# GNN and expert network in one launch: the second edge sum and the products with W2 and W3 as one stage

## The chip, the cores and the metric

One core of a Trainium2 chip runs the whole network in one launch; the other cores are idle. The time is the device time of that launch in microseconds, the median of several executions. Nothing is computed on the host but layout of the inputs (index windows, biases turned by partition).

## What is computed

`src` and `dst` are the edges of a graph on N = 6250 nodes, 106,250 of them with the self loops, sorted by target; D = 256. Cut to what matters here:

```python
def gcn_layer(h_in, W, b):
    h = h_in @ W
    msg = h[src] * (dinv[src] * dinv[dst])[:, None]
    return segment_sum(msg, dst) + h / deg[:, None] + b

h = relu(gcn_layer(layernorm(x), W1, b1))   # 256 -> 256
h = relu(gcn_layer(h, W2, b2))              # 256 -> 256
h = relu(gcn_layer(h, W3, b3))              # 256 -> 128
x = x + (h @ Wp + bp)
x = x + ffn0(layernorm(x))                  # top 2 of 8 experts, one routing for all
x = x + gat(layernorm(x))
x = x + ffn1(layernorm(x))                  # top 1 of 8 experts, 782 to 977 slots
```

The sum over edges is linear, so a layer's weight may stand before or after it.

## The kernel before

Nodes stand in 49 tiles of 128 (P). Every engine's work is written out by hand in the order in which it runs; engines meet at semaphores, and a stage (`Stage`) ends with a barrier of all engines, so nothing of a stage starts before the last instruction and the last awaited transfer of the one ahead.

**An edge sum** (`sum_edges`, run three times, with tags e1, e2, e3). The rows to be summed lie in SBUF as two fp16 halves (high and low), and in DRAM as a table. The 49 target tiles are split in two kinds. The first `dense` = 49 - `gathered` are done in blocks of `BLOCK_TILES` = 4 tiles: for each of the 49 source tiles (a step), four matmuls (two column halves k, two fp16 halves) multiply the source rows with a 128 x 512 slab of edge counts, which e1 builds and leaves in DRAM as `counts`; a slab of 7 source tiles is one load of 896 KB into a ring of three (`COUNT_RING`), issued by SP. After 49 steps `add_own` adds the tile's own rows (L976), and ScalarE copies the two sums out of PSUM (`keep_block`, L814). The sum is turned: features on partitions, 128 nodes of a tile on columns. The other `gathered` tiles (`GATHERED` = 22, 17, 9) are done by rows: 20 chunks of 128 edges a tile, each a gather of 128 rows of the table by an indirect DMA of GpSimd (L860), a 0/1 matrix made by VectorE ten chunks at a time (`mark_rows`, L885), and two matmuls 128x256 (L999); up to 16 chunks may be ahead of TensorE. The finished tile is copied (L827), transposed (L1010) and copied again (L814). The chunks are spread evenly over the steps, about one behind each step's four matmuls. In e2 that is 32 dense tiles, 8 blocks, 392 steps, and 340 chunks. In e2 all sums go to `m.agg`, 128 x 2 x 6272 fp32.

**The two products** (`project_nodes`, tag n2) follow e2 as a stage of their own, in blocks of four tiles again: TensorE multiplies `m.agg` with W2 (four fp32 matmuls 128x512, L1245, each two records in the trace) and adds b2 times the root of the degree as a matmul with one row (L1246); ScalarE rectifies both halves (L1278, `cols`); TensorE multiplies each tile with W3 (two fp32 matmuls 128x128 a tile, L1256); VectorE scales by 1/deg into `m.t3` (L1298) and keeps the largest value of each block (L1301). With the last block done, a chain over VectorE and TensorE turns the largest value into a power of two (L1305 to L1318); only then ScalarE and VectorE write the scaled high and low fp16 halves of all tiles (`t3_halves`, L1283 and L1324), and SP stores them as the table of the third sum (L1232). `m.t3` and `t3_halves` share the memory of `m.x`.

**Around them**: `update_nodes` (n1) ends ahead of e2 with a chain on VectorE (L1160 to L1179); e3 has the same form as e2 with 128 features, 40 dense tiles and 180 chunks, and reads its own rows from `t3_halves`.

## Time and profile before

| | us |
|---|---|
| median of 3 executions (lowest, highest) | 2804.76 (2802.14, 2810.26) |
| the profiled execution, by the same clock | 2801.15 |
| its span, first to last instruction | 2799.4 |
| e2: its first matmul to its last sum matmul | 843.09 to 1275.98 |
| n2: its first matmul to its last product | 1280.95 to 1378.07 |
| first matmul of e3 | 1404.54 |

The profile is one execution by the hardware profiler. Engines: PE is TensorE's matmul, PEld its weight load, DVE VectorE, ACT ScalarE, POOL GpSimd, SPq the queue from which SP issues DMAs. Matmul records overlap, since their ends are modelled; the distance from one start to the next tells what they cost. "Idle before" is how long the engine stood before a row, with what released it. All three stages above lie on the path to the end: each begins with a barrier.

### The profile page before, as it was taken

To read this page: it belongs to the slowest core of one execution; us is meant where nothing else is said; L and a number is where in the kernel's file an instruction comes from. 1 tells how busy PE (TensorE), PEld (TensorE's weight loads), DVE (VectorE), ACT (ScalarE), POOL (GpSimd) and SP (SyncE) were. 2 spreads that over 40 slices of the span, in tenths; PEclk is the share of its full clock that TensorE was granted. 3 is DMA by queue.
4 is the path that set the end of the run, shared out by engine and by line. 5 is a ranking of instruction groups with operands and counts; after the bars stand their busy time and mean duration, and the time that the engine had idled before them with its cause. 6 is when DMAs were issued, how large, how long until landed. Compare 5 with 4: busy or idle time off the path is not lost. (4 is left out here: it accounts for less than half of the span.)

```text
span 2799.4 us, 41808 instructions
## 1 busy us (share of the span) xinstructions
PE 2339.0 (84%) x14233; PEld 1644.1 (59%) x14233; DVE 1560.4 (56%) x2954; ACT 1035.4 (37%) x2458; POOL 1416.4 (51%) x1553
## 2 busy tenths in 40 slices
PE   6726999999879999999799998599967440699996
PEld 5614666666645555554345552499955440599996
DVE  7797999999790111111311126455567873477776
ACT  6144555555530000001100002355538551566663
POOL 0066777777507777770076652000042756266666
PEclk9998999999989999999899999799989555799998
DMA  7056888888637676660199971100003321231310
GB/s 234 16 159 241 304 300 314 305 313 299 240 100 236 226 227 223 223 223 16 47 302 298 305 230 47 38 0 0 0 16 89 100 86 53 80 105 59 93 35 3
DMA packets 241008, 432.67 MB, mean 155 GB/s; under 512 B 40552, under 2 KB 202490, under 8 KB 235721
## 3 DMA queue, kind: packets, MB, share of 16 engines
q1 hardware_dynamic: 180106, 239.74, 26.5%
q0 software_dynamic: 53728, 125.59, 14.2%
q10 hardware_dynamic: 7008, 65.21, 6.0%
q8 instruction: 95, 1.56, 0.2%
q14 instruction: 71, 0.57, 0.1%
HBM read 325.87 MB, written 116.37 MB: 158 GB/s over the span
## 5 line engine op out<-in xcount | busy, mean ns | idle before, releaser
L860 POOL DMA_INDIRECT e_row_ring<-table,row_source x960 | 917.5, 956 | 554.4 <-issue 510.0
L964 PE MATMUL ps<-e_counts,x 128*128 128x512 f16 (+1 forms) x3920 | 1031.1, 378 | 47.1 <-DMA e_counts<-counts 44.7
L964 PEld LDWEIGHTS ps<-e_counts,x 128*128 128x128 f16 x3920 | 370.9, 98 | 245.1 <-DMA e_counts<-counts 46.5
L885 DVE TENSOR_TENSOR e_row_hot<-row_place,ps 128x1280 f16<-128x1280 f16 x96 | 142.3, 1485 | 573.7 <-PE ps L999 573.5
L804 ACT CAST e_staging<-ps 128x392 f16<-128x392 f32 x640 | 307.2, 486 | 247.0 <-PE ps L955 224.1
L999 PE MATMUL ps<-e_row_ring,e_row_hot 128*128 128x256 f16 (+1 forms) x1920 | 339.3, 265 | 8.2 <-DMA e_row_ring<-table,row_source 8.1
L898 DVE TENSOR_TENSOR e_hot_hi<-digits,ps 128x1568 f16<-128x1568 f16 x160 | 284.9, 1781 | 0.0
L999 PEld LDWEIGHTS ps<-e_row_ring,e_row_hot 128*128 128x128 f16 x1920 | 185.4, 99 | 152.0 <-DMA e_row_ring<-table,row_source 11.9
L955 PEld LDWEIGHTS ps<-e_hot_hi,e_hot_lo 128*128 128x128 f16 x1280 | 178.6, 146 | 138.3 <-ACT e_staging L804 25.8
L955 PE MATMUL ps<-e_hot_hi,e_hot_lo 128*128 128x196 f16 x1280 | 217.7, 256 | 21.3 <-DVE e_hot_hi L898 15.4
L895 DVE TENSOR_TENSOR e_hot_lo<-digits,ps 128x1024 f16<-128x1024 f16 x160 | 194.8, 1218 | 49.4 <-PE ps L955 48.3
L1742 POOL TENSOR_TENSOR x<-x,beta 128x256 f32 (+1 forms) x49 | 42.0, 895 | 315.7 <-POOLq L74 315.7
L827 ACT COPY e_row_sum<-ps 128x256 f32<-128x256 f32 (+1 forms) x48 | 17.0, 353 | 441.3 <-PE ps L999 440.4
L1540 PE MATMUL ps<-exp_w_hi,exp_hid_lo 128*128 128x256 f32 x512 | 143.4, 280 | 0.0
L1540 PE MATMUL ps<-exp_w_hi,exp_hid_hi 128*128 128x256 f32 x512 | 142.8, 279 | 0.0
L1540 PE MATMUL ps<-exp_w_lo,exp_hid_hi 128*128 128x256 f32 x512 | 142.7, 279 | 0.0
L2361 ACT ACTIVATE exp_hid<-ps,exp_b 128x466 f32<-128x466 f32 (+1 forms) x128 | 84.9, 663 | 121.9 <-PE ps L1540 120.0
L1624 ACT ACTIVATE two_hid<-ps,f_b 128x512 f32<-128x512 f32 (+1 forms) x104 | 69.0, 664 | 130.7 <-PE ps L1540 129.2
L1650 DVE TENSOR_TENSOR two_hid_lo<-two_hid,two_hid_hi 128x512 fp32r<-128x512 f32 (+1 forms) x104 | 68.6, 661 | 87.1 <-ACT two_hid_hi L1630 85.9
L2453 DVE TENSOR_TENSOR exp_hid_lo<-exp_hid,exp_hid_hi 128x466 fp32r<-128x466 f32 (+1 forms) x128 | 85.0, 664 | 51.5 <-ACT exp_hid_hi L2366 51.5
L1540 PE MATMUL ps<-f_w_hi,two_hid_lo 128*128 128x256 f32 x392 | 110.6, 282 | 0.0
L1540 PE MATMUL ps<-f_w_lo,two_hid_hi 128*128 128x256 f32 x392 | 110.3, 281 | 0.0
(405 smaller groups left out, 4466.0 us busy)
## 6 DMA issues: line engine op xcount, KB each, us to landing
e_counts<-counts SPq DMA_DIRECT2D x168, 896.0 KB
counts<-e_staging ACTq DMA_DIRECT2D x40, 1568.0 KB
exp_w<-in_ffn_w SPq DMA_DIRECT2D x16, 1024.0 KB
e_row_ring<-table,row_source POOLq DMA_INDIRECT x960
table<-x SPq DMA_DIRECT2D x98, 128.0 KB, 2.0
x<-slots SPq DMA_DIRECT2D x64, 130.0 KB, 5.1
heads_table<-proj_out SPq DMA_DIRECT2D x49, 130.0 KB, 2.5
x<-in_x SPq DMA_DIRECT2D x1, 6144.0 KB
```

What stands on the lines that cost most here:

```text
L804: nc.scalar.copy(staging[:, t % STAGING, :, at * cell:(at + 1) * cell] .rearrange("p h (g d) -> p h g d", g=2), pair_ps(n).rearrange("p (g ...
L860: nc.gpsimd.indirect_dma_start(out=row_ring[:, x % (row_groups * G), :], out_offset=None, in_=table[:, :], in_offset=bass.IndirectOffsetOn ...
L885: nc.vector.tensor_tensor(row_hot[:, n % 2, :, :], m.row_place[:, listed(n // 2), first:first + half_tile].unsqueeze(2) .to_broadcast([P, ...
L895: nc.vector.tensor_tensor(hot_lo[:, i % HOT_SETS, :, :], m.digits[:, 0, at].unsqueeze(1).to_broadcast([P, P, HOT_SET]), scale_ps(P).unsque ...
L898: nc.vector.tensor_tensor(hot_hi[:, i % HOT_SETS, :, :], m.digits[:, 1, at].unsqueeze(2).to_broadcast([P, HOT_SET, W]), scale_ps(W).unsque ...
L955: mm = nc.tensor.matmul(pair_ps(n)[:, side * W:(side + 1) * W], hot_lo[:, i % HOT_SETS, :, j], hot_hi[:, i % HOT_SETS, j, :], start=True, ...
L964: mm = nc.tensor.matmul(block_ps(b, k), own[:, h, half_of(k, half)], ring[:, n % S, 0:tiles_of(b), h % L, :], start=(h == 0 and half == 0) ...
L999: mm = nc.tensor.matmul(row_ps(i), row_hot[:, x // half_tile % 2, c % half_tile, :], row_ring[:, x % (row_groups * G), half * width:(half ...
L1540: last = nc.tensor.matmul(out, left[i], right[j], start=start and n == 0, stop=stop and n == 2, skip_group_check=True)
L1624: nc.scalar.activation(hid[:, f % HID_RING, 0:width], m.ps[:, f % 4, 0:width], ACT.Gelu, bias=m.f0_b1[:, f // (F // 2), f % (F // 2):f % ( ...
L2361: nc.scalar.activation(hid[:, f % HID_RING, 0:width], m.ps[:, f % 4, 0:width], ACT.Relu, bias=b1[:, p, f:f + 1]).then_inc(relu_done, 1)
L2453: nc.vector.tensor_tensor(hid_lo[:, f, 0:width], hid[:, f % HID_RING, 0:width], hid_hi[:, f, 0:width].bitcast(F32), ALU.subtract).then_inc ...
```

## The change

`sum_edges("e2")` and `project_nodes` give way to `sum_and_project`, one stage. The edge sum in it is written as before, with these differences:

- **Units.** A finished block of dense tiles, or four finished tiles of the rows, is a unit. Each of the 13 units (7 of four dense tiles, one of three, 4 of four row tiles, one of two) has its products with W2 at two steps, k = 0 and two steps later k = 1, and those with W3 two steps after that, in between the matmuls of the sum. The sums stand in two buffers of four tiles (`sums`), no more in `m.agg`.
- **Bias.** b2 times the root is no matmul any more: VectorE adds it as it takes the product out of PSUM (`add_bias`), for which the root of all 6272 nodes stands on all 128 partitions: a DMA broadcast at the stage's start, 128 rows of 24.5 KB from one row of DRAM, into the first half of the memory of `m.agg`. ScalarE rectifies in place (`rectify`).
- **Scale.** The power of two is no longer taken from the largest value. It comes from a bound, 2^14 times the largest column sum of |W3|, made at the stage's start, times 1/deg of each row. So ScalarE writes the high half straight out of PSUM behind each unit's W3 product (`high_rows`), VectorE the low half (`low_rows`), and SP stores the unit between its loads. `t3_halves` lies in the second half of `m.agg`'s memory.
- **Split.** `GATHERED` is (22, 18, 9): in this stage 18 tiles by rows and 31 dense, so the last block has three tiles (matmuls 128x384), and 360 chunks are spread over 380 of the 392 steps (`ROWS_EARLY` = 12). The row sums use one PSUM bank instead of two.

```diff
-GATHERED = (22, 17, 9)
+GATHERED = (22, 18, 9)
+ROWS_EARLY = 12
...
+def sum_and_project(nc, m, a, tag, table, counts, gathered, table3, root_row):
...
+    for at, kind, tiles in ready:
+        u, start = len(units), max(at + 1, free)
+        units.append((kind, tiles))
+        products_at[start], products_at[start + 2], projects_at[start + 4] = (u, 0), (u, 1), u
+        free = start + 7
...
+            sp.dma_start(root, root_row.partition_broadcast(P)).then_inc(root_landed, 16)
+            sp.dma_start(m.wp[:], a["gnn_wp"]).then_inc(last_landed, 16)
+            sp.dma_start(m.bp[:], a["gnn_bp"].partition_broadcast(P)).then_inc(last_landed, 16)
...
+                def rectify(u, k):
+                    act.wait_ge(biased, u * DK + k + 1)
+                    width = len(units[u][1]) * P
+                    nc.scalar.activation(cols[:, k, 0:width], cols[:, k, 0:width], ACT.Relu).then_inc(rectified, 1)
...
+                def add_bias(u, k):
...
+                    dve.wait_ge(multiplied, u * DK + k + 1)
+                    if u:
+                        dve.wait_ge(projected, u)
+                    nc.vector.scalar_tensor_tensor(cols[:, k, 0:width], root[:, tiles[0] * P:tiles[0] * P + width],
+                                                   b2_col[:, k:k + 1], product_ps(k, width), ALU.mult,
+                                                   ALU.add).then_inc(biased, 1)
...
+            dve.wait_ge(row_scale_made, 1)
+            dve.wait_ge(root_landed, 16)
+            branch(dve, in_groups, anywhere)
...
+                def multiply_unit(u, k):
...
+                    if kind == "block":
+                        pe.wait_ge(block_kept, (tiles[0] // Q + 1) * DK)
+                    else:
+                        pe.wait_ge(turned_kept, tiles[-1] - dense + 1)
+                    if u:
+                        pe.wait_ge(low_kept, done_before[u])
+                    for i in range(DK):
+                        last = nc.tensor.matmul(product_ps(k, width), m.w2[:, i, k * P:(k + 1) * P],
+                                                sums[kind][:, i, 0:width], start=(i == 0), stop=(i == DK - 1))
+                    last.then_inc(multiplied, 1)
...
-            sum_edges(nc, m, "e2", table[1], counts, GATHERED[1])
             m.wp, m.bp = gb("wp", [P, D]), gb("bp", [P, D])
-            project_nodes(nc, m, a, "n2", table3, root_row)
+            sum_and_project(nc, m, a, "e2", table[1], counts, GATHERED[1], table3, root_row)
             sum_edges(nc, m, "e3", table3, counts, GATHERED[2], root_row=root_row)
```

Three places of the order. **SP at the start of the stage.** Before, this is e2, with L784 the loads of the counts:

```order
L1192 DMA table<-x 128x512 x49
L71 UNCONDITIONAL_BRANCH
L769 UNCONDITIONAL_BRANCH
L715 TENSOR_LOAD astray_flag
L715 ISA x2
L716 COMPARE_AND_BRANCH
L784 DMA e_counts<-counts 128x4x896 x56
```

And now, where `agg<-root_row` is the broadcast of the root, and `table<-agg` stores a unit:

```order
L1193 DMA table<-x 128x512 x49
L72 UNCONDITIONAL_BRANCH
L1306 UNCONDITIONAL_BRANCH
L1308 DMA agg<-root_row 128x6272
L1309 DMA wp<-in_gnn_wp 128x256
L1310 DMA bp<-in_gnn_bp 128x256
L1276 TENSOR_LOAD astray_flag
L1276 ISA x2
L1277 COMPARE_AND_BRANCH
L1328 DMA e_counts<-counts 128x4x896 x12
L1317 DMA table<-agg 128x4x256
```

Three loads have moved ahead of the counts, and the first of them is 3.2 MB. **TensorE at the end of the first block.** Before (L976 are the own rows, L964 the next block's steps, L999 the chunks):

```order
L964 MATMUL ps<-e_counts,x 128x512 x4
L999 MATMUL ps<-e_row_ring,e_row_hot 128x256 x2
L976 MATMUL ps<-ident_h,x 128x128 x16
L964 MATMUL ps<-e_counts,x 128x512 x8
L999 MATMUL ps<-e_row_ring,e_row_hot 128x256 x2
```

Now (L1547 own rows, L1538 steps, L1566 chunks, L1590 the products with W2, L1598 those with W3):

```order
L1547 MATMUL ps<-ident_h,x 128x128 x16
L1538 MATMUL ps<-e_counts,x 128x512 x4
L1566 MATMUL ps<-e_row_ring,e_row_hot 128x256 x2
L1538 MATMUL ps<-e_counts,x 128x512 x4
L1566 MATMUL ps<-e_row_ring,e_row_hot 128x256 x2
L1590 MATMUL ps<-e_block_sums,w 128x512 x2
L1538 MATMUL ps<-e_counts,x 128x512 x4
L1566 MATMUL ps<-e_row_ring,e_row_hot 128x256 x2
L1538 MATMUL ps<-e_counts,x 128x512 x4
L1566 MATMUL ps<-e_row_ring,e_row_hot 128x256 x2
L1590 MATMUL ps<-e_block_sums,w 128x512 x2
```

Each half of the W2 product is put behind two steps, and the W3 product stands two further steps on. **TensorE at the end of the stage.** Before, the end of n2 (L1267 and L1269 belong to the chain that makes the scale):

```order
L1245 MATMUL ps<-agg,w 128x128 x2
L1246 MATMUL ps<-n_root,b 128x128
L1256 MATMUL ps<-w,n_cols 128x128 x10
L1267 MATMUL ps<-ident,n_peak 1x128
L1269 MATMUL ps<-n_pair,ones 128x2
```

Now, behind the last block's steps:

```order
L1598 MATMUL ps<-w,e_cols 128x128 x4
L1538 MATMUL ps<-e_counts,x 128x384 x16
L1547 MATMUL ps<-ident_h,x 128x128 x12
L1590 MATMUL ps<-e_block_sums,w 128x384 x4
L1598 MATMUL ps<-w,e_cols 128x128 x6
```

Only the unit of the last block, three tiles, has no steps between its products; the chain for the scale is gone from here.

## Rows read from the trace of the kernel before

**Rows 1.** By stretch: length, busy PE, PEld, DVE, ACT, POOL, PEclk, DMA share, GB/s.

```profile
843.10:1276.00 432.90, 431.05 (x2444) 234.22 (x2444) 47.63 (x32) 19.80 (x47) 320.45 (x336) 0.99 0.68 218
...
1281.00:1378.00 97.00, 97.00 (x352) 47.23 (x352) 20.28 (x59) 13.47 (x26) 0.00 (x0) 0.98 0.00 1
1378.00:1404.50 26.50, 0.72 (x4) 0.37 (x3) 13.48 (x23) 6.64 (x7) 4.63 (x5) 0.60 0.61 183
838.30:843.10 4.80, 0.01 (x1) 0.01 (x1) 1.78 (x2) 0.00 (x0) 3.60 (x4) 0.50 1.01 364
```

**Rows 2.** Timeline, two steps inside e2: start, us, engine, line, operation.

```profile
1086.42 1.03 PE L964 MATMUL ps<-e_counts,x 128*128 128x512 f16 x4
1087.29 0.38 PE L999 MATMUL ps<-e_row_ring,e_row_hot 128*128 128x256 f16 x2
1087.51 1.03 PE L964 MATMUL ps<-e_counts,x 128*128 128x512 f16 x4
```

**Rows 3.** Timeline of e2: a gather of GpSimd, and a block's end.

```profile
1110.85 0.96 POOL L860 DMA_INDIRECT e_row_ring<-table,row_source  x1 [0.30 <-issue]
...
1113.51 1.06 PE L976 MATMUL ps<-ident_h,x 128*128 128x128 f16 x16
...
1114.60 1.07 ACT L814 COPY agg<-ps 128x512 f32<-128x512 f32 x2 [13.36 <-PE ps L976]
```

**Rows 4.** Timeline, TensorE in n2: W2 product, b2, W3 product, next block.

```profile
1368.71 1.98 PE L1245 MATMUL ps<-agg,w 128*128 128x512 f32 x4
...
1370.62 1.12 PE L1246 MATMUL ps<-n_root,b 1*128 1x512 f32 x2
...
1371.67 2.05 PE L1256 MATMUL ps<-w,n_cols 128*128 128x128 f32 x16
...
1373.56 0.61 PE L1245 MATMUL ps<-agg,w 128*128 128x128 f32 x4
```

**Rows 5.** Timeline around the start of e2.

```profile
834.83 0.48 DVE L1179 TENSOR_SCALAR w<-w,n_inverse 128x128 f32<-128x128 f32 x2
836.70 61.29 SPq L784 DMA_DIRECT2D e_counts<-counts  x10
...
837.33 0.95 POOL L860 DMA_INDIRECT e_row_ring<-table,row_source  x1 [85.89 <-issue]
...
843.09 3.60 PE L964 MATMUL ps<-e_counts,x 128*128 128x512 f16 x8 [8.68 <-DMA e_counts<-counts]
```

**Rows 6.** Timeline of e3's start.

```profile
1397.36 0.24 SPq L772 DMA_DIRECT2D e_root<-root_row  x1
...
1398.57 1.47 SPq L784 DMA_DIRECT2D e_counts<-counts  x3
...
1404.54 2.74 PE L964 MATMUL ps<-e_counts,x 128*128 128x512 f16 x6 [23.24 <-DMA e_counts<-counts]
```

**Rows 7.** Timeline between e2 and n2: the root's row of 24.5 KB.

```profile
1278.23 0.28 SPq L1227 DMA_DIRECT2D n_root<-root_row  x1
...
1280.95 3.68 PE L1245 MATMUL ps<-agg,w 128*128 128x512 f32 x4 [4.75 <-DMA n_root<-root_row]
```

**Rows 8.** DMA issues by line: KB each, median us to landing.

```profile
table<-x SPq DMA_DIRECT2D x98, 128.0 KB, 2.0
```

**Rows 9.** Groups by line and form: xcount, busy, mean ns, idle before.

```profile
L1278 ACT ACTIVATE n_cols<-ps 128x512 f32<-128x512 f32 x24 | 13.0, 595 | 82.5 <-PE ps L1246 82.5
...
L1148 DVE SCALAR_TENSOR_TENSOR n_w_abs<-w 128x512 f32<-128x512 f32 x1 | 0.6, 628 | 0.0
...
L1298 DVE TENSOR_SCALAR x<-ps,n_dinv_square 128x128 f32<-128x128 f32 x49 | 15.1, 345 | 79.3 <-PE ps L1256 79.0
```

**Rows 10.** The same view of e1: gathers, and VectorE beside them.

```profile
L860 POOL DMA_INDIRECT e_row_ring<-table,row_source x437 | 417.8, 956 | 144.4 <-issue 125.8 <-PE ps L999 18.6
...
L898 DVE TENSOR_TENSOR e_hot_hi<-digits,ps 128x1568 f16<-128x1568 f16 x159 | 283.1, 1781 | 0.0
L895 DVE TENSOR_TENSOR e_hot_lo<-digits,ps 128x1024 f16<-128x1024 f16 x158 | 192.4, 1218 | 49.4 <-PE ps L955 48.3
```

## What the change will do, and why

> **What bounds the kernel now.** I read the busy time by stretch first. In e2 TensorE works 431.05 of 432.90 us [rows 1]: the stage is as long as its matmuls. In n2 it works all of 97.00 us, while VectorE has 20.28 and ScalarE 13.47 us of work; between n2 and e3 it works 0.72 of 26.50 us [rows 1]. So the path is: TensorE, TensorE, and then 26.5 us in which everything but TensorE ends a stage and starts the next. The timeline gives the unit prices. Two neighbouring steps with their chunk start 1.09 us apart, of which the four 128x512 matmuls take 0.87 and the chunk's two 128x256 take 0.22 [rows 2]: 216 ns and 108 ns, so 128 columns cost 54 ns, and the weight loads are hidden. A product with W2 (one k, two fp32 matmuls 128x512) takes 1.91 us, the one-row matmul for b2 1.05 us though it does almost nothing, the W3 products of four tiles 1.89 us [rows 4].
>
> GpSimd is the second engine of e2: a gather is 0.96 us and 0.30 us pass before the next [rows 3], 1.26 us a chunk; 340 of them are 428 us beside TensorE's 433. That matters here, since the change asks for 360.
>
> **The change part by part.** Reference is the profiled execution, 2801.15 us. I compare the distance from 843.09, where e2's matmuls start [rows 5], to 1404.54, where e3's do [rows 6], 561.5 us; nothing ahead or behind changes, as e3 has the same work and only reads its own rows from another place in SBUF.
>
> *Taken away:* everything from 1275.98, the end of the last own rows, to 1404.54: 128.6 us. It holds the start of n2, its 97 us and the 26.5 us behind it.
>
> *Sum with another split.* The last block has 128 columns less in 49 steps x 4 matmuls: 196 x 54 ns = 10.6 us less. 20 chunks more are 40 matmuls at 108 ns, 4.3 us more; the 18th row tile's own rows, transposes and one dense tile's own rows less leave +0.2. Together -6.1 us.
>
> *Products inside the stage.* A full unit costs 2 x 1.91 + 1.89 = 5.7 us of TensorE [rows 4], without b2. 11 such units, and one of two tiles for 3.1 us, stand among the steps: 65.9 us. Since TensorE is full, all of it is on the path. The bounds: in the rows each wide fp32 matmul lets the next weight load show for 0.1 to 0.2 us, and next to fp16 work that may be less (60 us in all) or come at both ends (70 us).
>
> *What must hide.* Behind a W2 product VectorE adds the bias (128x512; the nearest row, a SCALAR_TENSOR_TENSOR of this size, is 628 ns) and ScalarE rectifies (595 ns) [rows 9]. With two signals that is some 1.4 us, and the next thing that needs it stands two steps on, 2.2 us. The W3 product is followed by four scaled writes of each engine, 0.35 us each by the nearest row (128x128, L1298) [rows 9], 2.8 us, and the next unit starts three steps on at the earliest, 3.2 us. If the cover were gone, a unit would cost 1.4 us more. `mark_rows` (1.49 us of VectorE, waiting for TensorE) stands in VectorE's queue between these; from the schedule's numbers none of the 34 later calls falls between a product and its bias, one falls ahead of a unit's low halves, with 40 steps to spare. ScalarE's copies of the two block sums take 1.07 us [rows 3] and the product that needs them is behind two steps. I take 1.5 us of waits for all units, 0 to 8.
>
> *Gathers.* 360 x 1.26 = 454 us from 837.3 [rows 5], ready at 1291, while TensorE's last chunk is due near 1335. Locally, 41 to 49 steps with no unit between them use a chunk each 1.12 us, so the 16 chunks of the ring shrink by at most 6. No wait.
>
> At this place the Trainium skill speaks against the change. The rows first: 437 gathers in e1 take 956 ns each, beside a VectorE that works nearly without a gap (283.1 + 192.4 us and more) [rows 10], and the same 0.96 us in e2, where VectorE is nearly idle [rows 3]. The skill's page "SBUF — State Buffer", section "SBUF: two separate sides", says that VectorE and GpSimd share one pair of ports as an exclusive lock, and that GpSimd can't write its DMA descriptors while VectorE holds it. [...] The rows show no such cost, so I put in nothing.
>
> *The start is later.* VectorE must have the root before its first `mark_rows`, and SP's queue holds 3.21 MB of root and 0.26 MB of `wp` and `bp` ahead of the first counts. The DMA engines move 364 GB/s at e2's start [rows 1], 104 of it for gathers (131 KB in 1.26 us). So 3.47 MB at 260 GB/s are 13.3 us, at the full 364 they are 9.5 us; 1.2 us come back, as the broadcast is issued ahead of the branch (1397.36 against 1398.57 in e3 [rows 6]). +8 to +12 us; I take 11. W3's column sums, the transposes of b2 and the small chain on VectorE (some 5 us) lie under that. If the broadcast moves slower, each 10% is 1 us; upper bound for the range: half the rate, +21.
>
> *The tail.* Behind the last own rows nothing covers the unit of three tiles: copies 1.0; two products at three quarters of 1.91, 2.9; bias, rectify and signals 1.2; W3 1.4; high and low halves 1.05 + 1.05; issue and landing of the store 2.4 (128 KB land in 2.0 [rows 8]); the barrier 0.9 (from VectorE's last work at 835.31 to SP's first load at 836.70 it is 1.4 with the branch [rows 5]). Then what e3 needs from SP's first issue to its first matmul, 1404.54 - 1397.36 = 7.2 us [rows 6]. Together 19.1 us.
>
> Sum: -128.6 - 6.1 + 65.9 + 1.5 + 11 + 19.1 = -37.2 us. 2801.15 - 37.2 = 2764.0. The runs before have their median 3.6 us above the profiled execution and their lowest 1.0 above it, so I forecast **2765 us**. Of the 37 us, 26 are the b2 matmuls (24 x 1.05 us and two small ones); the rest is 26.5 + 5 us of stage ends traded for a later start and a bare tail. The range of this case from the bounds: start -3/+10, products -6/+4, waits -1.5/+6.5, tail -3/+3: about 2754 to 2780.
>
> **The rivals.**
>
> A, slower: *the broadcast runs on one DMA engine.* One row of 24.5 KB goes from issue to use in 2.72 us [rows 7], 2.0 of which any transfer needs [rows 8]: 0.72 us a row. 128 rows one after another are 92 us, TensorE starts at 930 instead of 854, and the time is 2764 + 76 = 2840. It turns into a loss from a transfer of 48 us, below 67 GB/s. For it: one source row read 128 times is a form that the trace has only for far shorter rows (`bp`). Against it: loads of 128 partitions fill the engines (share 1.01) [rows 1]. The skill's page "DMA: Bandwidth & Descriptors", section "Why a DMA increments its semaphore by 16 and not by 1", has the number of engines follow from the slowest dimension of the access pattern, here 128, so all 16; by it the time is that of the sum.
>
> B, *the cover is too short.* Product, bias, rectify, W3 product don't fit in their steps, and TensorE stands 1.4 us in each of 12 units: 17 us, 2782. For it: the slack is 0.8 us, and two engines in series have never been put beside this rhythm in the trace.
>
> C, *GpSimd becomes the bound.* If the ring is not full when a unit ends, the 329 steps outside the units go at 1.26 instead of 1.12 us: 46 us at most, and with some 10 that the units' own 5.7 us give back the gain is gone: 2764 + 36 = 2800, within 0.3%. Against it the late start, in which the ring fills, and the count above, by which it never runs empty.
>
> **How the numbers follow.** Forecast 0.76, B 0.13, C 0.04, A 0.07 (with other ways to a loss of this size, all in the start). A measurement here can tell about 0.3%, 8.4 us, from no change; the forecast and B are faster by more than that: 0.89; C is the same, 0.04; A slower, 0.07. The range reaches from 2751 to 2786: it holds the forecast's bounds and B, and leaves out A and C.
>
> **What will show it.** First matmul of the merged stage near 854 (843 before), its last sum matmul near 1348, e3's first near 1367. TensorE busy over 98% between 858 and 1348, chunk and step prices as in [rows 2], W2 products 1.8 to 1.9 us. A start near 930 is A; idle time ahead of the W3 products with VectorE or ScalarE as releaser is B; waits of the chunk matmuls for the gather's DMA is C. The sum is wrong as a whole if the fp32 products cost more beside fp16 work than in a row of their own, or if the clock granted over the stage is below the 0.99 of e2.

## The result, and the profile after

| | before | changed |
|---|---|---|
| median of 4 executions (lowest, highest), us | 2804.26 (2802.14, 2810.26) | 2762.84 (2761.86, 2763.72) |
| the profiled execution, us | 2801.15 | 2763.72 |
| its span, us | 2799.4 | 2762.0 |

The ratio is 0.985, with a 95% interval of 0.9838 to 0.9863: 41.4 us faster. 2765 was forecast, in a range from 2751 to 2786.

The profiled executions are only 37.4 us apart, since they differ outside the edit too: the last instruction of n1 starts at 834.83 us before [rows 5] and at 837.28 in the changed kernel. All distances below are therefore counted from that instruction (the anchor): from it to e3's first matmul it is 569.7 us before and 528.2 us now, 41.5 us less, which is what the medians say.

First the stretches of the changed kernel, columns as in [rows 1]: the stage from its first matmul to its last own rows, then the tail up to e3's first matmul, and ahead of both the start.

```profile
857.40:1345.10 487.70, 484.89 (x2764) 275.58 (x2764) 80.76 (x104) 48.71 (x120) 330.96 (x346) 1.00 0.63 200
1345.10:1365.50 20.40, 4.49 (x22) 2.87 (x22) 5.35 (x8) 2.79 (x7) 3.93 (x5) 0.76 0.25 80
838.50:857.40 18.90, 1.65 (x6) 1.25 (x6) 5.21 (x14) 0.00 (x0) 13.39 (x14) 0.50 0.92 337
```

TensorE works 484.89 of 487.70 us, 99.4%. The DMA engines are busy for 0.92 of the start at 337 GB/s, and TensorE stands. The timeline of the start, which answers to [rows 5]:

```profile
837.28 0.48 DVE L1180 TENSOR_SCALAR w<-w,n_inverse 128x128 f32<-128x128 f32 x2
838.46 0.34 SPq L1308 DMA_DIRECT2D agg<-root_row  x1
...
839.77 0.95 POOL L1416 DMA_INDIRECT e_row_ring<-table,row_source  x1 [88.79 <-issue]
...
840.82 9.10 SPq L1328 DMA_DIRECT2D e_counts<-counts  x3
...
841.87 0.25 DVE L1524 TENSOR_SCALAR e_row_scale<-e_row_scale,t_scale 128x49 f32<-128x49 f32 x1
...
851.94 2.89 DVE L1448 TENSOR_TENSOR e_row_hot<-row_place,ps 128x1280 f16<-128x1280 f16 x2 [9.82 <-DMA agg<-root_row]
...
857.41 3.57 PE L1538 MATMUL ps<-e_counts,x 128*128 128x512 f16 x8 [16.77 <-DMA e_counts<-counts]
```

The root is there 13.5 us behind its issue (838.46 to 851.94), the first slab of counts 5.5 us later. The chain for the bound is over at 841.87 and covered. The first unit, in the timeline of TensorE, VectorE and ScalarE:

```profile
916.00 1.88 PE L1590 MATMUL ps<-e_block_sums,w 128*128 128x512 f32 x4
...
917.72 1.03 PE L1538 MATMUL ps<-e_counts,x 128*128 128x512 f16 x4
...
919.88 1.88 PE L1590 MATMUL ps<-e_block_sums,w 128*128 128x512 f32 x4
...
921.60 1.03 PE L1538 MATMUL ps<-e_counts,x 128*128 128x512 f16 x4
921.80 0.75 DVE L1460 SCALAR_TENSOR_TENSOR e_cols<-agg,e_b_col,ps 128x512 f32<-128x512 f32 x1 [3.14 <-PE ps L1590]
...
922.58 0.63 ACT L1372 ACTIVATE e_cols<-e_cols 128x512 f32<-128x512 f32 x1 [3.25 <-DVE e_cols L1460]
...
923.76 1.95 PE L1598 MATMUL ps<-w,e_cols 128*128 128x128 f32 x16
...
925.55 1.03 PE L1538 MATMUL ps<-e_counts,x 128*128 128x512 f16 x4
```

From start to start a W2 product costs 1.72 us (916.00 to 917.72), where [rows 4] have 1.91, and the W3 products 1.79 against 1.89. VectorE and ScalarE are done at 923.21, 0.55 us ahead of the W3 product. All waits of TensorE from 836 to 1368 us, by the view of waits (us in total, times, the longest):

```profile
PE ps L1538 <- DMA e_counts<-counts: 16.8, 1, 16.8
PE ps L965 <- DMA e_counts<-counts: 13.7, 1, 13.7
...
PE ps L1538 <- ACT e_block_sums L1355: 1.8, 7, 0.4
...
PE ps L1598 <- ACT e_cols L1372: 1.3, 1, 1.3
PE ps L1566 <- DMA e_row_ring<-table,row_source: 1.0, 1, 1.0
PE ps L1590 <- ACT e_block_sums L1355: 0.9, 1, 0.9
```

The first two are the start and e3's start, L1598 and L1590 the bare unit at the end; two rows left out, 2.1 and 1.8 us, stand ahead of the stage. Within the stage there are 2.8 us, and 1.8 of these are the block ends that e2 had too (1.7 there). The tail, in the timeline:

```profile
1344.29 0.83 PE L1547 MATMUL ps<-ident_h,x 128*128 128x128 f16 x12
1345.16 0.86 ACT L1355 COPY e_block_sums<-ps 128x384 f32<-128x384 f32 x2 [2.64 <-PE ps L1547]
1346.07 2.85 PE L1590 MATMUL ps<-e_block_sums,w 128*128 128x384 f32 x8 [0.95 <-ACT e_block_sums L1355]
...
1350.18 1.60 PE L1598 MATMUL ps<-w,e_cols 128*128 128x128 f32 x12 [1.26 <-ACT e_cols L1372]
...
1352.74 0.87 DVE L1467 SCALAR_TENSOR_TENSOR agg<-ps,e_row_scale,agg 128x128 f16<-128x128 f32 x3 [3.17 <-ACT agg L1377]
1359.02 0.30 SPq L773 DMA_DIRECT2D e_root<-root_row  x1
...
1365.49 1.04 PE L965 MATMUL ps<-e_counts,agg 128*128 128x512 f16 x2 [13.70 <-DMA e_counts<-counts]
```

### The profile page after: what moved, and what is told of

It is laid out like the page before. It is cut to its first block and busy times, and to the rows that moved or that the text cites. A ratio compares the mean times of both kernels' runs of the same rounds, so it can differ in the third digit from the quotient of the medians.

```text
span 2762.0 us, 41892 instructions
## 1 busy us (share of the span) xinstructions
PE 2306.8 (84%) x14224; PEld 1641.1 (59%) x14224; DVE 1567.8 (57%) x2963; ACT 1046.1 (38%) x2502; POOL 1435.4 (52%) x1573
## 5 line engine op out<-in xcount | busy, mean ns | idle before, releaser
L861 POOL DMA_INDIRECT e_row_ring<-table,row_source x620 | 592.6, 956 | 268.4 <-issue 226.1
L1416 POOL DMA_INDIRECT e_row_ring<-table,row_source x360 | 344.3, 957 | 230.9 <-issue 191.1
L965 PE MATMUL ps<-e_counts,x 128*128 128x512 f16 (+1 forms) x1372 | 400.5, 374 | 12.0 <-DMA e_counts<-counts 11.5
L1538 PE MATMUL ps<-e_counts,x 128*128 128x512 f16 (+1 forms) x1568 | 390.8, 374 | 18.6 <-DMA e_counts<-counts 16.8
L965 PE MATMUL ps<-e_counts,agg 128*128 128x512 f16 x980 | 236.1, 382 | 15.3 <-DMA e_counts<-counts 15.3
L1538 PEld LDWEIGHTS ps<-e_counts,x 128*128 128x128 f16 x1568 | 152.9, 98 | 134.3 <-DMA e_counts<-counts 17.2
L1000 PE MATMUL ps<-e_row_ring,e_row_hot 128*128 128x256 f16 (+1 forms) x1240 | 210.2, 262 | 8.2 <-DMA e_row_ring<-table,row_source 8.2
L1000 PEld LDWEIGHTS ps<-e_row_ring,e_row_hot 128*128 128x128 f16 x1240 | 119.5, 99 | 77.7 <-DMA e_row_ring<-table,row_source 10.3
L965 PEld LDWEIGHTS ps<-e_counts,x 128*128 128x128 f16 x1372 | 130.1, 98 | 22.0 <-DMA e_counts<-counts 11.9
L965 PEld LDWEIGHTS ps<-e_counts,agg 128*128 128x128 f16 x980 | 88.7, 98 | 89.5 <-DMA e_counts<-counts 16.4
L1566 PE MATMUL ps<-e_row_ring,e_row_hot 128*128 128x256 f16 x720 | 137.4, 273 | 1.0 <-DMA e_row_ring<-table,row_source 1.0
```

Of the source, the lines that this page charges most:

```text
L861: nc.gpsimd.indirect_dma_start(out=row_ring[:, x % (row_groups * G), :], out_offset=None, in_=table[:, :], in_offset=bass.IndirectOffsetOn ...
L965: mm = nc.tensor.matmul(block_ps(b, k), own[:, h, half_of(k, half)], ring[:, n % S, 0:tiles_of(b), h % L, :], start=(h == 0 and half == 0) ...
L1000: mm = nc.tensor.matmul(row_ps(i), row_hot[:, x // half_tile % 2, c % half_tile, :], row_ring[:, x % (row_groups * G), half * width:(half ...
L1416: nc.gpsimd.indirect_dma_start(out=row_ring[:, x % (row_groups * G), :], out_offset=None, in_=table[:, :], in_offset=bass.IndirectOffsetOn ...
L1538: mm = nc.tensor.matmul(block_ps(b, k), m.h[:, h, half_of(k, half)], ring[:, n % S, 0:tiles_of(b), h % L, :], start=(h == 0 and half == 0) ...
L1566: mm = nc.tensor.matmul(row_ps(), row_hot[:, x // half_tile % 2, c % half_tile, :], row_ring[:, x % (row_groups * G), half * D:(half + 1) ...
```

## The experiments

My theory after the result: TensorE's own work decides the stage; b2 was worth more than its own rows show; the broadcast of the root costs the start. The rivals: that the gain is the merging itself, the stage ends saved; and that GpSimd or the chain of VectorE and ScalarE behind a product sets the pace. All kernels stand in one table. Ratios are to the kernel before, run on the same chip in the same minutes (its medians there: 2806.5 to 2806.6 for root_late, b2_matmul, before_bound, before_no_b2, w2_twice, tight, split17 and split20, 2807.8 for the others). Where two kernels of different runs are compared, the difference of their ratios times 2805 us counts. "Start" is anchor to first matmul, "stage" first matmul to the end of the last own rows, "tail" from there to e3's first matmul, all in the profiled execution; kernels with e2 and n2 as two stages have no such stage, and their cells stay empty.

| kernel | median, us | ratio (95% interval) | start | stage | tail |
|---|---|---|---|---|---|
| changed | 2762.84 | 0.985 (0.9838 to 0.9863) | 20.1 | 487.7 | 20.4 |
| before_no_b2 | 2773.66 | 0.9886 (0.9869 to 0.9903) | 8.1 | | |
| before_bound | 2793.36 | 0.9954 (0.9938 to 0.997) | 8.1 | | |
| b2_matmul | 2784.14 | 0.9918 (0.9901 to 0.9934) | 8.7 | 516.6 | 23.0 |
| w2_twice | 2806.22 | 1.0003 (0.9993 to 1.0013) | 21.0 | 527.6 | 22.4 |
| tight | 2776.33 | 0.9897 (0.9881 to 0.9914) | 20.1 | 500.0 | 20.8 |
| split17 | 2766.23 | 0.9858 (0.9841 to 0.9874) | 20.2 | 490.8 | 22.1 |
| split19 | 2766.36 | 0.9851 (0.9832 to 0.9871) | 20.2 | 494.1 | 15.6 |
| split20 | 2780.6 | 0.9915 (0.9898 to 0.9931) | 21.1 | 508.8 | 15.3 |
| before18 | 2827.56 | 1.0079 (1.0058 to 1.01) | 8.1 | | |
| root_late | 2759.39 | 0.9834 (0.9818 to 0.985) | 7.2 | 496.8 | 22.1 |
| root_pieces | 2757.77 | 0.9829 (0.9814 to 0.9845) | 7.4 | 494.0 | 19.6 |
| rows_later | 2751.24 | 0.9802 (0.9788 to 0.9815) | 7.1 | 489.4 | 21.2 |

### What the parts are worth in the old stages

**before_no_b2**: the kernel before, without the one-row matmuls; it leaves out the bias b2.

```diff
-                        nc.tensor.matmul(product_ps(b, k), m.w2[:, i, out], m.agg[:, i, at], start=(i == 0), stop=False)
-                    last = nc.tensor.matmul(product_ps(b, k), m.b2[0:1, out], root[0:1, at], start=False, stop=True)
+                        last = nc.tensor.matmul(product_ps(b, k), m.w2[:, i, out], m.agg[:, i, at], start=(i == 0),
+                                                stop=(i == DK - 1))
```

> The kernel before without the 26 one-row matmuls that add b2 times the root (the bias of the second layer is left out). Theory: TensorE is the whole of n2, and each costs 1.05 us (24 wide ones, two of 0.4): n2 is 26 us shorter, 2778 us. Rival: part of it hides other waits of n2 (ScalarE's rectification, 1.19 us for a block, or the ring of four row tiles), and the gain is 15 us or less, 2789 us.

By its ratio 32 us less than before, 6 more than the 26 I had priced; from the anchor to e3 it is 538.3 us, 31.4 less. TensorE's timeline in n2 of this kernel shows why:

```profile
1292.26 1.95 PE L1256 MATMUL ps<-w,n_cols 128*128 128x128 f32 x16
1294.04 3.60 PE L1245 MATMUL ps<-agg,w 128*128 128x512 f32 x8
1297.48 1.95 PE L1256 MATMUL ps<-w,n_cols 128*128 128x128 f32 x16
```

Two W2 products take 3.44 us (1294.04 to 1297.48), 1.72 each, and W3 takes 1.78. Both are the prices of the merged stage: beside the one-row matmul they are 1.91 and 1.89. A full block loses 2 x (1.05 + 0.19) + 0.11 = 2.6 us, and 12 of them 31 us: all but one of the 32.

**before_bound**: the kernel before with the bound for the scale, so the halves are written block by block within n2.

```diff
+            pe.wait_ge(w3_abs_made, 1)
+            for k in range(DK):
+                last = nc.tensor.matmul(m.ps[:, 7, 0:P], m.ones[:], w3_abs[:, k, :], start=(k == 0), stop=(k == DK - 1))
+            last.then_inc(w3_summed, 1)
...
-            pe.wait_ge(peak_made, 1)
-            nc.tensor.transpose(m.ps[0:1, 0, 0:P], peak[:], m.ident[:]).then_inc(peak_turned, 1)
...
-                sp.wait_ge(low_kept, i + 1)
+                sp.wait_ge(low_kept, (i + 1) * step)
```

> The kernel before, its two stages kept, with only the scale as a bound: made at the start of n2 from the column sums of |W3|; ScalarE and VectorE write the halves of each tile straight from PSUM, and the chain and the halves at the end are gone. Theory (the 26.5 us behind n2 are 12 us of scale and halves and 14 us of store, barrier and first load): first matmul of e3 comes 14 to 15 us behind the last product instead of 26.5, the products start 1 to 2 us later for the chain at the start, 2804.3 - 11 = 2793 us. Rival (the halves per tile make ScalarE and VectorE the bound of n2, whose TensorE ring of four tiles then waits): n2 itself gets longer by 5 us or more and the gain falls below 6 us, 2798 us or more.

2793.36, and 557.0 us from the anchor to e3, 12.7 less than before: the theory. Bound and b2 together are 45 us if the two add up, the whole change is 42 by its ratio. So what is left for making one stage of two, with its new split, is about nothing: the broadcast that the bias on VectorE needs costs 12 us at the start. That share is a difference; no run made the two stages one without the other two parts.

### Prices in the merged stage

**b2_matmul**: the changed kernel with b2 as a one-row matmul again; the root is then one row, no broadcast.

```diff
+                    last = nc.tensor.matmul(product_ps(k, width), m.b2[0:1, k * P:(k + 1) * P],
+                                            root[0:1, tiles[0] * P:tiles[0] * P + width], start=False, stop=True)
...
-                    nc.vector.scalar_tensor_tensor(cols[:, k, 0:width], root[:, tiles[0] * P:tiles[0] * P + width],
-                                                   b2_col[:, k:k + 1], product_ps(k, width), ALU.mult,
-                                                   ALU.add).then_inc(biased, 1)
+                    nc.vector.tensor_copy(cols[:, k, 0:width], product_ps(k, width)).then_inc(biased, 1)
```

> The merged stage with the bias as a one-row matmul behind each W2 product, as in the kernel before; VectorE only copies the product out, and the root is loaded as one row of 24.5 KB. Theory (TensorE is the path, every matmul put into the stage lengthens it): 26 such matmuls, 22 of them 128x512 at 0.85 to 1.05 us, make the stage's body 21 to 25 us longer; the start comes 10 to 11 us earlier, as nothing large is broadcast: 2762.8 + 23 - 11 = 2775 us. Rival (the bias on VectorE saved TensorE nothing, as its time was hidden or is paid as waits): body unchanged, 2752 us.

The theory's direction held, not its size: the start is 11.4 us shorter, so the broadcast's price is shown, but the stage is 28.9 us longer. Its one-row matmuls (L1589) in the timeline:

```profile
915.80 0.59 PE L1587 MATMUL ps<-e_block_sums,w 128*128 128x512 f32 x1
916.32 1.12 PE L1589 MATMUL ps<-agg,b 1*128 1x512 f32 x2
917.37 0.82 PE L1535 MATMUL ps<-e_counts,x 128*128 128x512 f16 x3
```

1.05 us each, as in n2. With 0.09 us more for each W2 product (914.51 to 916.32 in the same unit) that is 1.14 us for each of the 23 products' worth inside the stage, 26 of the 28.9 us; 0.8 are more waits for gathers (1.8 us against 1.0), and 2 stay without a place. Net, with its later start, the bias on VectorE is worth 19 us in this stage by the ratios.

**w2_twice**: each W2 product is done twice.

```diff
-                    for i in range(DK):
+                    for again in range(2):
+                        for i in range(DK):
```

> The changed kernel with every W2 product done twice (the second overwrites the first, the output is the same). Theory (a W2 product costs 1.72 us in the trace of the changed kernel, 1.29 with three tiles, 0.87 with two, all of it on the path): 22 x 1.72 + 2 x 1.29 + 2 x 0.87 = 42 us more, 2805 us, above the kernel before. Rival (what I had put in before, 1.91 us with its exposed weight load): 46 to 47 us, 2809 us. Rival (the stage is bound by GpSimd or by the cover, so that TensorE's extra work hides in part): 35 us or less, 2798 us.

43 us more than the changed kernel by the ratios. In the profiled executions the stage is 39.9 us longer, the tail 2.0 and the start 0.9. Stage and tail give some 42 us for 11 full units and two smaller ones, the equal of 12.25 full ones or 24.5 products: 1.71 us each. TensorE's work stands on the path one to one.

**tight**: the second product and the W3 product one step apart instead of two.

```diff
-        products_at[start], products_at[start + 2], projects_at[start + 4] = (u, 0), (u, 1), u
+        products_at[start], products_at[start + 1], projects_at[start + 2] = (u, 0), (u, 1), u
```

> The changed kernel with one step instead of two between a unit's two W2 products, and one between them and its W3 product. Theory (from the product's end to the end of its rectification are 1.61 us in the trace of the changed kernel, and a step with its chunk is 1.08 us, two are 2.15 and hide it): TensorE waits 0.5 us ahead of each of 12 W3 products, 6 us more, 2769 us. Rival (there is slack elsewhere and nothing waits): 2763 us. Rival (each handover costs more than its records show): 15 us or more, 2778 us.

13 us, twice what I expected, and nearer to the second rival (15 us or more: a handover costs more than its records show). The waits with the same columns as above, over the stage and its tail:

```profile
PE ps L1598 <- ACT e_cols L1372: 9.0, 13, 2.9
```

1.3 of them are the tail's; 7.7 are new. TensorE's timeline in the first unit shows that a wait costs more than its record:

```profile
920.36 0.38 PE L1566 MATMUL ps<-e_row_ring,e_row_hot 128*128 128x256 f16 x2
921.16 2.05 PE L1598 MATMUL ps<-w,e_cols 128*128 128x128 f32 x16 [0.42 <-ACT e_cols L1372]
923.04 1.03 PE L1538 MATMUL ps<-e_counts,x 128*128 128x512 f16 x4
```

A chunk takes 0.22 us without a wait, so the delay ahead of L1598 is 0.58 us for a recorded 0.42, and the W3 products take 1.88 instead of 1.79: 0.25 us a unit on top, 3 us in all, if every unit is like this one. That leaves 1.6 of the 12.3 us by which the stage is longer, and the longest wait shows where they are (the last row is a stretch, with the columns of [rows 1]):

```profile
1311.34 1.49 DVE L1448 TENSOR_TENSOR e_row_hot<-row_place,ps 128x1280 f16<-128x1280 f16 x1 [2.71 <-PE ps L1566]
...
1314.20 3.45 PE L1598 MATMUL ps<-w,e_cols 128*128 128x128 f32 x16 [2.90 <-ACT e_cols L1372]
1317.49 0.81 PE L1538 MATMUL ps<-e_counts,x 128*128 128x384 f16 x4
...
1314.00:1318.00 4.00, 3.80 (x20) 3.60 (x21) 0.00 (x0) 0.46 (x3) 2.18 (x3) 0.60 0.38 109
```

Here a `mark_rows` of 1.49 us stands ahead of the bias, TensorE waits 2.90 us, and behind the wait the granted clock is 0.60 of the full one, a mean between its two levels, 1.2 and 2.4 GHz. So these W3 products take 3.29 us (1314.20 to 1317.49) instead of 1.88: 1.4 of the 1.6 us. One step of cover is too little for product, bias and rectification; two steps cover them with half a microsecond to spare.

### The split between dense tiles and rows

**split17**, **split19**, **split20**: `GATHERED` with 17, 19 or 20 in the middle.

```diff
-GATHERED = (22, 18, 9)
+GATHERED = (22, 17, 9)
```

> The changed kernel with 17 gathered tiles as before, so 32 dense tiles and a last block of four. Theory (TensorE is the bound, GpSimd is not): 10.6 us more for the dense columns, 4.5 less for 20 chunks, and the bare last unit of four tiles instead of three is 2 us longer: 8 us more, 2771 us. Rival (GpSimd holds the stage up at 18): the time stays or falls, 2763 us or less.

> The changed kernel with 19 tiles by rows. 17 gave 2766.2 us, 18 gave 2762.8, 20 gave 2780.6 with 16.2 us of waits for gathers. Theory, 380 gathers at 1.26 us are 479 us, about as long as TensorE's 484 less 6: the dense columns saved (6 us) are given back in part, waits for gathers 3 to 8 us, 2759 to 2766 us. Rival, the ring covers them all and the gain comes in full: 2756 to 2758 us. Second rival, the waits are already most of those of 20: over 2770 us.

> The changed kernel with 20 gathered tiles, 29 dense ones and a last block of one tile. TensorE alone would need 12 us less for the dense columns, 9 more for 40 chunks, and the bare last unit is 4 us shorter: 2756 us. Theory: GpSimd becomes the bound here, 400 gathers at 1.26 us are 504 us from 839.8 to 1344, the last chunk comes there and the rest of the steps and the last unit behind it; TensorE shows waits for the gathers of 10 us and more in the last block, whose steps are short, and the time is 2764 to 2770 us. Rival (gathers still hidden): 2756 us.

**before18**: the kernel before with 18 in that place.

> The kernel before with 18 tiles by rows instead of 17, nothing else. Theory, 18 pays only in the merged stage, where the products give GpSimd time: here 360 gathers at 1.26 us are 454 us against 427 us of matmuls, so TensorE waits for gathers, the sum ends some 17 us later, 2815 to 2824 us. Rival, TensorE stays the bound and the split gains its 6 us here too: 2798 to 2800 us.

17 costs 2 to 3 us (ratio, median) and not 8, and its interval overlaps that of 18. In its profiled execution it is 3.1 us in the stage and 1.7 in the tail. 1.3 of what is missing is that the unit of two tiles inside becomes one of one, which I had left out, and 1.0 the changed kernel's wait for a gather, which is gone; the rest stays open. 19 is level with 18 by the ratio, 0.9851 against 0.985, at the top of the 2759 to 2766 us expected. 20 costs 18 us: 2780.6, where 2764 to 2770 were expected. TensorE's waits for gathers, first in split19 and then in split20:

```profile
PE ps L1566 <- DMA e_row_ring<-table,row_source: 6.4, 3, 3.5
```

```profile
PE ps L1566 <- DMA e_row_ring<-table,row_source: 18.0, 11, 4.0
```

So the gathers become the bound between 18 and 20, and they do so in the last block: by the same view over 1320 to 1370 us, 5.6 of the 6.4 us and 13.5 of the 18.0 stand there. With two tiles or one left in the block its steps are short (four matmuls of 256 columns are 0.43 us, of 128 columns 0.22), while a gather still comes each 1.26 us. In the kernel before, GpSimd is the bound already at 18: before18 is 22 us slower than the kernel before by the ratio; its 2827.6 lies above the 2815 to 2824 expected. The sum's matmuls end 454.0 us behind their start, GpSimd issues its 360 gathers at 1.26 us each without a pause (838.73 to 1291.71), and TensorE has this wait:

```profile
PE ps L999 <- DMA e_row_ring<-table,row_source: 19.7, 20, 2.5
```

The eighteenth tile by rows, which costs 22 us there, costs nothing in the merged stage, because the products make that stage 55 us longer and so give GpSimd time. That it gains 2 to 3 us is not clear of noise.

### The start

**root_late**: the broadcast is issued behind the first three slabs of counts, and VectorE waits for it at its first bias.

```diff
-            sp.dma_start(root, root_row.partition_broadcast(P)).then_inc(root_landed, 16)
...
+                    if n == S - 1:
+                        load_root()
...
                     if u:
                         dve.wait_ge(projected, u)
+                    elif k == 0:
+                        dve.wait_ge(root_landed, 16)
...
-            dve.wait_ge(root_landed, 16)
             branch(dve, in_groups, anywhere)
```

> The broadcast of the root (3.2 MB), wp and bp are issued behind the stage's third load of counts instead of ahead of the first, and VectorE waits for the root ahead of its first bias instead of ahead of its first marks. Theory (the late start is the 3.47 MB in the queue ahead of the counts): the first matmul of the stage comes 8 to 9 us behind VectorE's last work of the stage ahead, as in the kernel before (7.8 us), not 19.6 us as in the changed kernel; all else stays, since the broadcast then moves beside 15 us of loaded slabs and is needed only at step 51: 11 us less, 2752 us. Rival (the bytes only move, and the slabs of the first block then come late): TensorE waits for the counts at the 4th or 5th slab for 5 to 10 us, and the time is 2758 to 2763 us.

The start is 12.9 us shorter, and 9.1 of that are given back in the stage. The time lies where the rival had it (2758 to 2763 us), but not for its reason: TensorE waits for the counts at the start alone. Two of its three waits for gathers stand in the first 16 us of its timeline:

```profile
846.80 0.61 PE L1572 MATMUL ps<-e_row_ring,e_row_hot 128*128 128x256 f16 x2 [1.70 <-DMA e_row_ring<-table,row_source]
...
856.32 0.39 PE L1572 MATMUL ps<-e_row_ring,e_row_hot 128*128 128x256 f16 x2 [3.46 <-DMA e_row_ring<-table,row_source]
```

There are two readings: the gathers' data are held up by 3.2 MB in one piece, or their ring, which in the changed kernel fills for 18 us before TensorE begins (839.77 to 857.41), is now short from the outset. TensorE takes the chunks in groups of four, so such a wait ends when the fourth gather of its group has landed. For the group used at 856.32 that gather is this one:

```profile
845.17 0.96 POOL L1420 DMA_INDIRECT e_row_ring<-table,row_source  x1 [0.30 <-issue]
```

It took 11.2 us from its start to its use. In before18, which has no broadcast, the twenty groups that TensorE waited for took 2.9 to 5.7 us. So the 3.46 us are held-up data.

**root_pieces**: the broadcast in seven pieces, one behind each slab from the third on (the edit is shown against root_late).

```diff
-            def load_root():
-                sp.dma_start(root, root_row.partition_broadcast(P)).then_inc(root_landed, 16)
+            def load_root(i):
+                part = slice(i * L * P, (i + 1) * L * P)
+                sp.dma_start(root[:, part], root_row[part].partition_broadcast(P)).then_inc(root_landed, 16)
```

> The broadcast of the root goes in seven pieces of 459 KB, one behind each count slab from the third on (two behind the eighth), wp and bp behind them; VectorE waits for all seven at its first bias. root_late gained 12.9 us at the start and lost 9.1 in the body, with 6.2 us of waits for gathers in the first 25 us. Theory, the loss is gathers' data held up by the 3.2 MB in one piece: the start stays near 7 us behind the anchor, the body comes back to 489 to 491 us, the time is 2753 to 2755 us. Rival, what is lost is the head start of GpSimd (20 us before the first matmul in the changed kernel, 7 here), so that the ring is short in any case: the body stays near 497 us, 2759 us. Second rival, the low clock of TensorE's first 15 us costs the rest: waits gone, yet the body 3 us too long, 2757 us.

The stage is 494.0 us, nearer to the rival's 497 than to 489 to 491, and the waits have not gone but moved:

```profile
849.09 0.39 PE L1580 MATMUL ps<-e_row_ring,e_row_hot 128*128 128x256 f16 x2 [1.66 <-DMA e_row_ring<-table,row_source]
868.78 0.39 PE L1580 MATMUL ps<-e_row_ring,e_row_hot 128*128 128x256 f16 x2 [2.21 <-DMA e_row_ring<-table,row_source]
894.33 0.39 PE L1580 MATMUL ps<-e_row_ring,e_row_hot 128*128 128x256 f16 x2 [1.55 <-DMA e_row_ring<-table,row_source]
```

The fourth gathers of these three groups started at 842.41, 862.60 and 887.83, so they took 6.7, 6.2 and 6.5 us to their use, where beside the single piece it was 11.2. b2_matmul settles how much of this is held-up data, as it starts early too and has no broadcast. There the same three groups wait, for much less, by the view of waits:

```profile
PE ps L1563 <- DMA e_row_ring<-table,row_source: 1.8, 3, 1.0
```

So 1.8 us are a short ring alone, and root_pieces has 5.4. Up to the third wait, counted from the first matmul, root_pieces is 3.4 us behind b2_matmul (50.8 against 47.4 us). 1.2 us of it are that its gathers started later against TensorE, 2.2 us that the gather took 6.5 us to its use and not 4.3. Both readings hold: the ring is short, and the pieces still hold its data up.

The stage of root_late is 2.8 us longer, though its waits for gathers are as long (6.2 against 6.5 us). Its granted clock is the difference. The same stretch, first in root_late and then in root_pieces:

```profile
855.00:860.00 5.00, 3.68 (x12) 1.62 (x13) 0.00 (x0) 0.00 (x0) 3.81 (x4) 0.68 0.98 311
```

```profile
855.00:860.00 5.00, 5.00 (x29) 2.67 (x28) 0.00 (x0) 0.00 (x0) 3.82 (x4) 1.00 0.90 312
```

Behind its wait of 3.46 us root_late takes 4.1 us for two steps and three chunks (856.32 to 860.40), which take 2.4 at the full clock. Ahead of it the clock is 0.50, 1.2 GHz, up to 850 us, where two chunks with their steps (846.80 to 850.53) take 3.7 us, and 2.2 in root_pieces (849.09 to 851.27). Together these are 3.2 us. The second rival, that the low clock of the start makes the stage of root_pieces longer, is not what is seen: of the 6.3 us by which it is longer than in the changed kernel, 5.4 are the three waits.

**rows_later**: root_pieces with the chunks beginning eight steps later.

```diff
+ROWS_LATE = 8
...
-        due = lambda n: gathered * C * min(n, steps - ROWS_EARLY) // (steps - ROWS_EARLY)
+        due = lambda n: gathered * C * min(max(n - ROWS_LATE, 0), spread) // spread
```

> root_pieces, and the chunks of the rows begin 8 steps later, so they are spread over 372 steps instead of 380. In root_pieces TensorE waited 6.5 us for gathers, 1.66, 2.21 and 1.55 of them at 849, 869 and 894 us, though the root came in small pieces. Theory, that is the missing head start: VectorE's wait for the root used to hold back the rows until 16 chunks lay in the ring. With 8 bare steps ahead (7 us, some 6 chunks) the three waits go, the body falls from 494.0 to 488 to 490 us, and the time from 2757.8 to 2752 to 2754 us. Rival, the transfers of the first 60 us hold the gathers up (274 GB/s with the root's pieces against 210 without): the waits stay, 2757 to 2759 us. Second rival, the denser chunks run the ring dry further on: new waits after 900 us, 2757 us or more.

The ratio falls from 0.9829 to 0.9802, and the two intervals overlap by a hair (0.9814 to 0.9815); the median, 2751.24, lies just under the 2752 to 2754 that I expected. The stage is back at 489.4 us. TensorE's first ten steps (839.57 to 851.05) have no wait behind the first, and over the whole stage it waits once for a gather:

```profile
839.57 11.65 PE L1554 MATMUL ps<-e_counts,x 128*128 128x512 f16 x40 [3.74 <-DMA e_counts<-counts]
```

```profile
PE ps L1582 <- DMA e_row_ring<-table,row_source: 1.3, 1, 1.3
```

The three early waits are gone though the same pieces of the root are in flight. GpSimd now waits for a free place in its ring from its seventeenth gather on, which it does nowhere before 900 us in root_pieces:

```profile
855.65 0.95 POOL L1430 DMA_INDIRECT e_row_ring<-table,row_source  x1 [0.82 <-PE ps L1582]
```

So a full ring removes the waits, those for late data among them. This version is 56.5 us faster than the kernel before in the same minutes, and beats the changed kernel: 0.9802 against 0.985 (intervals apart), 13 us, of which the distance from anchor to e3 shows 10.4 (528.2 to 517.8).

## Why the prediction was right, and where it was off

By its own terms, all as distances in the profiled executions:

| term | predicted, us | measured, us |
|---|---|---|
| start is later | +11 | +11.9 (8.3 to 20.1) |
| the stage against e2's 432.9 | +61.3 (-6.1 + 65.9 + 1.5) | +54.8 |
| from the last own rows to e3 | 19.1, where 128.6 were | 20.4 |
| sum | -37.2 | -41.5 |

- **What bounds it** held: TensorE works 99.4% of the stage, and w2_twice passes added work on one to one.
- **The price of a product failed.** The step was "a full unit costs 2 x 1.91 + 1.89 = 5.7 us ... without b2". It is 2 x 1.72 + 1.79 = 5.23. The 1.91 from [rows 4] was the distance to a one-row matmul, and I took it for a price of the W2 product alone; before_no_b2 shows 1.72 in the old stage as well. 11 x 5.23 and 2.6 for the unit of two tiles are 60.1 us, the lower bound I had named for the term, not 65.9. With it the stage adds up: 432.9 - 6.1 + 60.1 + 1.0 of waits is 487.9, and 487.7 were measured. For the same reason "26 are the b2 matmuls" was too little; they are 31 to 32.
- **Waits**: 1.5 us, to be 0 to 8; TensorE is idle for 2.8 us, against 1.85 in e2: 1.0 more. Rival B was wrong, though near: the slack was 0.55 us, not 0.8, mostly since the bias took 747 ns, not 628 (the rectification 630, not 595), and tight, which takes one step of the cover away, costs 13 us.
- **The later start**: 11.9 of 8 to 12 us. Rival A is excluded: 3.21 MB landed in 13.5 us. The Trainium skill, "DMA: Bandwidth & Descriptors", section "Why a DMA increments its semaphore by 16 and not by 1", has the engines follow from the slowest dimension; by that rule the broadcast uses all 16, and the trace agrees: the 16 engines' mean share is 0.92 at 337 GB/s, where one engine alone could add a sixteenth.
- **Gathers**: 957 ns each beside 104 VectorE instructions in the stage, 956 in e1 [rows 10], and one wait of 1.0 us in 360 chunks. It comes at 1330.82, in the last block: the count that said "no wait" took 1.12 us for every chunk, while the three-tile steps there go at 0.87 us with their chunk (1324.69 to 1325.56). Rival C was wrong for 18 tiles; split20 and before18 show it at work. By the Trainium skill, "SBUF — State Buffer", section "SBUF: two separate sides", the lock on the shared ports is for VectorE instructions in a two-port mode or with two inputs in SBUF, and the latter only against a GpSimd operation that reads SBUF. Bias and low halves each have an input in PSUM, so they are not of the second kind, and which mode they ran in no run here shows: the section speaks against the change less than the prediction has it. The trace has no cost of them, 957 ns against 956.
- **The tail**: 20.4 against 19.1. Up to VectorE's end (1353.61) it is 8.5 us, by my items 8.6. From there to SP's first load of e3 (1359.02), store and barrier, it is 5.4 where I had 2.4 + 0.9, and from that load to the first matmul 6.5 where I had 7.2.
- **The number itself** was nearer than its terms. The sum was 4.3 us too cautious, and I then added 1 us for the distance between the profiled execution and the others, which was 3.1 to the median. By luck the two misses cancel to 2.2; and within the sum a start and a tail taken 2.2 us too short hid part of the 6.5 us by which the stage was taken too long.
- **What the change is worth by part**: b2 32 us and the bound 13, both measured in the two old stages, and the rest, merging and split, about -3 by difference. That last figure holds 12 us lost to a broadcast ahead of the counts; with it out of the way and the ring given its head start (rows_later) the rest comes to about 10.

What stays open: 2 us of b2_matmul's stage, a part of why 17 tiles cost so little, and what merging is worth alone, without the bound and the new bias.

## What to carry to other kernels

Read the price of an instruction where its neighbour is the one it will have after the edit: a matmul ahead of a one-row matmul looked a tenth dearer than it is. When a stage waits at its start, ask what the wait was doing for others; here it filled GpSimd's ring and kept the gathers clear of late data, and whoever removes it has to give that head start back, by starting the ring's consumer some steps later. A split between two engines that was right for one stage is to be set anew when work joins that stage.

## What was unexpected of the hardware

- A one-row fp32 matmul of 512 columns costs 1.05 us, more than half of a product with 256 rows (1.72), and makes its neighbours dearer: 0.19 us on each W2 product and 0.11 on the W3 products of a block in n2, 0.09 on a W2 product beside fp16 work.
- VectorE's bias (128x512 fp32, one operand in PSUM) took 747 ns, the instruction of the same form in [rows 9], with its operands in SBUF, 628 ns.
- A wait of TensorE costs more than its record: 0.58 us for 0.42, and 0.09 on the matmuls behind it. Two of the longest waits cost clock as well: behind 2.90 us in tight the granted clock was 0.60 over 4 us and the W3 products took 3.29 us instead of 1.88, behind 3.46 us in root_late it was 0.68 over 5 us.
- A gather took 2.9 to 5.7 us from its start to the matmul that waited for it in before18, and 11.2 us beside a broadcast of 3.2 MB in root_late.
